# Joining the odd block's mask bits by an adding DMA from GpSimd instead of by VectorE

### What does this kernel compute?

```python
def gat(h, mask, W, ...):               # called three times with the same mask
    Wh = h @ W
    e = leaky_relu(u + v.T + c)         # u, v: one number per node, from Wh
    att = softmax(where(adj > 0, e, -big), axis=1)
    return att @ Wh
h = relu(layernorm(x))
x = x + gat(h, adj, ...) + bias
h = relu(layernorm(x))
outs = [h]
for i in range(2):
    h = 0.2 * h0 + 0.8 * elu(gat(h, adj, ...))
    outs.append(h)
x = x + concat(outs) @ mlp_w + mlp_b
```

### What was edited?

The join moves from VectorE to GpSimd, which issues a DMA from `oddbits` to `mask` whose destination adds per byte. The two bits of a byte never overlap, so adding and or-ing are alike. GpSimd waits for what VectorE waited for. The semaphore `edges_ready` becomes two, one for each `oddbits` buffer, that count 16 per transfer. On GpSimd the joins of the first pair stand ahead of the bias addition; those of the other pairs stand in the loop of groups, ahead of the row step of the same group.

```diff
+                def join(pair, g):
+                    pool.wait_ge(stage_read, unit(0, pair, 1, g) + 1)
+                    pool.wait_ge(pos_ready, unit(0, pair, 0, g) + 1)
+                    pool.dma_start(edges(pair, g).bitcast(U8), oddbits[:, g % 2, :].bitcast(U8), accum_op=ALU.add).then_inc(edges_ready[g % 2], 16)
+
                 for g in range(NG):
                     if EARLY <= g + 3 < NG:
                         low(layer, g + 3)
+                    if layer == 0:
+                        join(0, g)
...
                         if layer < 2 and m >= 0 and g == LOW_AT:
                             low(layer + 1, m)
+                        if layer == 0 and not u and not first:
+                            join(pair, g)
                         if layer == 0 and g in POOL_AT and not (first and not u):
                             row_step_of_pool(POOL_STEPS[POOL_AT.index(g)], *before(pair, u))
...
# VectorE, convert
                 if u and g >= 2:
-                    dve.wait_ge(edges_ready, pair * NG + (g - 1))
+                    dve.wait_ge(edges_ready[g % 2], 16 * ((pair * NG + g) // 2))
...
# VectorE, bits
-                    def join(g):
-                        dve.wait_ge(stage_read, unit(0, pair, 1, g) + 1)
-                        dve.wait_ge(pos_ready, unit(0, pair, 0, g) + 1)
-                        dve.tensor_tensor(edges(pair, g), edges(pair, g), oddbits[:, g % 2, :], ALU.bitwise_or).then_inc(edges_ready, 1)
-
...
                         if layer == 0 and u:
-                            dve.wait_ge(edges_ready, pair * NG + (g + 1))
+                            dve.wait_ge(edges_ready[g % 2], 16 * ((pair * NG + g) // 2 + 1))
...
-                        if layer == 0 and not u and g:
-                            join(g - 1)
...
-                    if layer == 0 and not u:
-                        join(NG - 1)
```

More of the change, by code:

```diff
@@ L170, in build @@
         stage_read = sem("stage_read")
-        edges_ready = sem("edges_ready")
+        edges_ready = [sem("edges_ready0"), sem("edges_ready1")]
         act_signs = sem("act_signs")
```

### Where does the old version spend its time?

The page is one execution under the profiler, slowest core; times in us unless marked ns, Lnnn a source line. Parts: engine busy times, 40 slices in busy tenths (PEclk is TensorE's granted clock), DMA queues, the critical chain, the costliest instruction groups (busy, mean ns, idle before and its releaser), DMA issues.

```text
span 761.3 us, 16422 instructions
## 1 busy us (share of the span) xinstructions
PE 630.6 (83%) x6561; PEld 598.7 (79%) x6561; DVE 622.0 (82%) x1263; ACT 472.8 (62%) x863; POOL 143.7 (19%) x120
## 2 busy tenths in 40 slices
PE   3836688787888876766999999997579999999985
PEld 2635678686877875655999999997479999999975
DVE  5689999899899997479877998887399778877782
ACT  2478567559676586176566677784287656766540
POOL 2223322514325144115000220120020000000000
PEclk9999799999999999967999999999789999999998
DMA  7998599899889910000000000000000000000000
GB/s 279 180 288 235 182 336 240 319 213 331 292 176 363 254 50 3 1 1 14 16 15 16 1 16 16 15 16 1 1 15 15 22 4 20 23 22 23 9 1 15
DMA packets 28204, 76.85 MB, mean 101 GB/s; under 512 B 15104, under 2 KB 16352, under 8 KB 19936
## 3 DMA queue, kind: packets, MB, share of 16 engines
q1 hardware_dynamic: 12096, 69.46, 29.8%
q10 hardware_dynamic: 16032, 6.34, 3.8%
HBM read 74.70 MB, written 1.10 MB: 100 GB/s over the span
## 4 chain that ended last, share of the span: by engine, by line
PE 48%; DVE 8%; issue 3%; ACT 1%; POOL 1%; ACTq 0%; DVEq 0%; POOLq 0%
PE ps L445 44%; PE ps L408 3%; PE ps L395 1%; DVE room L1049 1%; DVE room L1069 1%; DVE S L955 1%; ACT signs L694 1%; DVE yf L843 1%; DVE signs L895 1%; DVE yf L837 1%; DVE Y L852 0%; DVE S L960 0%; POOL Y L516 0%; POOL room L516 0%; DVE num L975 0%
## 5 line engine op out<-in xcount | busy, mean ns | idle before, releaser
L445 PE MATMUL ps<-Y,room 128*128 128x195 bf16 x4096 | 379.1, 254 | 67.4 <-DVE room L1049 44.0
L445 PEld LDWEIGHTS ps<-Y,room 128*128 128x128 fp8e4 x4096 | 361.4, 100 | 81.4 <-issue 63.9
L694 ACT ACTIVATE signs<-U,vc 128x512 int8<-128x512 f32 x640 | 403.5, 708 | 30.4 <-DVE room L1069 15.2
L1069 DVE SCALAR_TENSOR_TENSOR room<-mask,signs 128x512 uint32<-128x512 uint32 x192 | 139.0, 724 | 52.6 <-issue 52.1
L1049 DVE SCALAR_TENSOR_TENSOR room<-mask,room 128x512 uint32<-128x512 uint32 x192 | 138.5, 721 | 0.8
L445 PE MATMUL ps<-room 128*128 128x195 bf16 x1024 | 96.3, 254 | 9.5 <-DVE room L1049 6.0
L445 PEld LDWEIGHTS ps<-room 128*128 128x128 fp8e4 x1024 | 90.8, 100 | 12.2 <-issue 6.2
L445 PE MATMUL ps<-Yodd,room 128*128 128x195 bf16 x1024 | 91.3, 249 | 6.3 <-DVE room L1049 5.4
L445 PEld LDWEIGHTS ps<-Yodd,room 128*128 128x128 fp8e4 x1024 | 88.6, 98 | 7.6 <-issue 4.6
L604 ACT ACTIVATE hT<-ps 64x512 f32<-64x512 f32 (+1 forms) x27 | 14.7, 543 | 89.1 <-PE ps L395 89.0
L895 DVE TENSOR_SCALAR signs<-U,nvc 128x512 uint8<-128x512 f32 x128 | 66.6, 520 | 0.0
(11 more groups left out here) (113 smaller groups left out, 426.1 us busy)
## 6 DMA issues: line engine op xcount, KB each, us to landing
room<-adj_dram SPq DMA_DIRECT2D x64, 1024.0 KB, 9.1
U<-u_rows_dram ACTq DMA_DIRECT2D x24, 256.0 KB, 6.9
X<-x_dram SPq DMA_DIRECT2D x4, 256.0 KB, 4.0
out_dram<-X SPq DMA_DIRECT2D x7, 128.0 KB, 3.1
u_rows_dram<-vu ACTq DMA_DIRECT2D x17, 2.0 KB, 11.8
out_dram<-X SPq DMA_DIRECT2D x2, 64.0 KB, 1.6
rhs<-w_dram SPq DMA_DIRECT2D x1, 48.0 KB, 3.9
signs<-wT_dram SPq DMA_DIRECT2D x1, 48.0 KB, 3.5
```

Source lines behind the costliest of these rows:

```text
L445: last = pe.matmul(bank(u, i)[:, k * PARTS * E1:(k + 1) * PARTS * E1], weights(s, which, jj, i), yhat(layer, j, k), start=(j == 0 and k == ...
L694: last = act.activation(s8[:, jj * BW:(jj + 1) * BW], urow(layer, pair, u), ACT.Sign, bias=vc[:, j:j + 1])
L1069: dve.scalar_tensor_tensor(out=slot(s, 0), in0=edges(pair, g), scalar=bit, in1=signs[:, g % TSLOTS, :], op0=ALU.bitwise_and, op1=ALU.bitwi ...
```

### How long did it take before?

| | before |
|---|---|
| median of 3 runs | 761.45 us |
| profiled execution | 763.08 us |
| its span | 761.3 us |
| TensorE matmul busy | 630.6 us (83%) |
| VectorE busy | 622.0 us (82%) |
| ScalarE busy | 472.8 us (62%) |
| GpSimd busy | 143.7 us (19%) |
| adjacency loads | 64 x 1024 KB, median 9.1 us from issue to landing |

### Did it help?

Run time went up by 6.0%.

The changed kernel takes 806.53 us (median of 4 runs, 805.57 to 809.3) beside 761.59 us for the kernel before on the same chip: 45 us more, a ratio of 1.0598 (95% interval 1.058 to 1.0616).

A forecast was written before the change was run, and what follows sets the result against it. VectorE was taken to bound the kernel during adjacency loading. Removing joins alone gave near 741 us; landing waits (5 to 53 us, removed joins counted) and partly hidden row-step waits (4 to 6 us in three blocks) led to 789 us, 757 to 832.

The forecast's parts named there:

- the wait named as the cause: Even blocks: the odd block's conversion of group g waits for the join of g-2 to land, 8 to 12 us after its product.
- The rival: Joins land within about 5 us, no conversion waits, and the kernel ends near 742 us; chance of faster 0.20.
- 19 to 22 us off VectorE: Adjacency load stretch, 60 to 282 us: removing 31 recorded joins, some 0.6 us each, takes 19 to 22 us off VectorE.
- 5 to 53 us more from waits for landings, the joins already counted: Odd block's conversions waiting for joins: 0.2 to 2.2 us more for each of six groups in four even blocks.
- Slower loads were to shorten the landings: Adjacency load stretch: waiting conversions slow the loads, which should shorten DMA landings; no separate size given.
- 8 to 12 us from product to landing: From a group's second mask product to its join's landing: 8 to 12 us, beside 11.9 us for a 256 KB transfer.
- 4 to 6 us more in three even blocks: GpSimd's three row steps stand behind waiting joins: VectorE waits 4 to 6 us more in three even blocks, partly hidden.

### Why was the prediction right, and which of its terms were not?

The kernel became 45 us slower, 806.5 us, because the join left VectorE, where it cost 0.7 us, for DMA engines that had little room for it. Two things made it late there. The adding took 84 us of all 16 engines' time (the time that its packets took) in a stage where they were already 0.93 busy; and scattered 4-byte stores of row terms had slowed the engines when the first join of a block was issued. The odd block's conversion, two groups later, waited for the landing: 57.2 us, against 22.3 us of joins removed. VectorE's longer waits for GpSimd's row steps, 10.8 us, are the rest.

- **Forecast slower, 789 us, 757 to 832.** The direction, the range and the wait named as the cause held; that the sum came out is in part luck, as two of its steps below did not hold. The rival (joins land within about 5 us, 742 us) did not happen: they landed in 4.8 us at the least, 6.6 in the median, 16.6 at the most.
- **19 to 22 us off VectorE.** It held nearly: VectorE's busy time fell by 24.2 us, of which the 32 joins were 23.0.
- **5 to 53 us more from waits for landings, the joins already counted.** The size held, 57.2 less 22.3 is 35 us, but not the picture behind it, 0.2 to 2.2 us for each of six groups in four even blocks. Four waits of 9.5 to 12.2 us at the head of the even blocks made 42.4 us. The time between a group's second mask product and the conversion that needs its join had been read as at most 8 us in one block of the kernel before; it was up to 8.8 us there. Slower loads were to shorten the landings; a 1 MB load then landed in 8.0 us in the median (100 to 260 us) instead of 9.2, which did not help the first join of a block.
- **8 to 12 us from product to landing, with a 256 KB row fetch of ScalarE, 11.9 us, as the nearest price.** This term was mis-sized at both ends: a join landed 6.6 us after its issue in the median, and the first of a block, in the case looked at, 15.8 us after its product. The price of the row fetch was in good part that of the scattered store of row terms (512 pieces of 4 bytes) ahead of it on the same queue. With the row terms stored as 16 rows of 128 bytes (row stores) the kernel before took 757.6 us, and the same fetch landed in 5.6 us in the median. In the changed kernel, row stores cut the four long waits to 18.8 us and the time to 782.9 us.
- **The DMA engines as a limit** were missing from the sum. With eight buffers for the odd bits in the first three pairs no conversion there waited for a join, and yet the time fell only to 792.9 us: 26.2 us of waits for loads came up. With the same eight buffers, copying the same bytes instead of adding them gave 758.4 us, and adding with row stores 764.4 us.
- **4 to 6 us more in three even blocks, as GpSimd's row steps stand behind its joins.** VectorE's waits for its row steps grew by 10.8 us, somewhat less than 12 to 18. Putting the row steps ahead of the joins gave only 2.4 us while the DMA engines were full (tried with eight buffers, from 792.9 to 790.5 us).

Two other causes were put to the test or read from the trace. The backlog of loads was not the main one: with two loads in flight instead of four the long waits for joins stayed at 7.4 to 9.8 us in three of the four pairs of row blocks and the kernel took 841.1 us. The Trainium skill, SBUF — State Buffer, section "SBUF: two separate sides", says that VectorE in a two-port mode can keep GpSimd from writing the descriptors of its DMAs. The trace does not bear that out as the cause of the long waits: GpSimd's issue took 902 ns in the median and 2.2 us at the most, and VectorE stood idle for the 9.5 us before 225.77 us in which the joins were not yet there. VectorE was busy in the 6 us before that, so a share in the late start is not excluded; but with VectorE's work alike, row stores alone took away more than half of the long waits.

The Trainium skill, DMA: Bandwidth & Descriptors, section "Issuing engines are not separate DMA queues", says that transfers of all issuing engines run on the same 16 DMA engines and interleave. The runs agree: a store issued by ScalarE delayed joins issued by GpSimd (long waits of 42.4 us in all, and 18.8 with row stores), and with eight buffers SyncE's loads landed in 16.0 us beside adding joins and in 8.6 us beside copying ones.

What stays open: whether the adding itself or its more numerous packets (4608 against 2560) take four times the engine time of a copy, why a 2 KB store in 4-byte pieces slows the loads for so long, and what the 18.8 us of long waits that row stores left are made of. Copying with only two buffers of odd bits, as the changed kernel has them, was not run, so how much of the 45 us the adding costs there is known only as an estimate, about 15 us, from joins that added 64 instead of 2048 bytes of a partition (791.9 us). The gains of single repairs do not add up, since behind each wait stood the other.

### What carries over to other kernels?

Before work moves from an engine to a DMA, add up the engine time that the DMA queues already take in that stage, and price the new transfer by engine time and not only by its bytes; an adding transfer took four times that of a copy of the same bytes here. Look for scattered stores near the place where it is issued, and give its landing more than two buffers of slack. When a wait is removed and the time hardly moves, read which wait took its place: two limits may lie one beneath the other.

### What did the runs show of the hardware that was not expected?

- 8.39 MB from one part of the on-chip memory to another took 84 us of 16 DMA engines' time when added per byte, in 4608 packets, and 21 us when copied, in 2560 packets.
- 2 KB of row terms stored in 4-byte pieces delayed what shared the engines: in a stretch that began some 3 us after the issue of one, the loads moved 0.34 MB in 3 us instead of 1.11. In the kernel before, with 16 rows per store, the median landing of a 1 MB load fell from 9.2 to 5.0 us and that of a 256 KB row fetch from 11.9 to 5.6 us, though its time fell only 0.7% by it.
